# The first product of two mixture-of-experts stages, written out transposed, with its weights copied to fixed addresses

**Trace summary.** The page is one execution under the profiler, slowest core; times in us unless marked ns, Lnnn a source line. Parts: engine busy times, 40 slices in busy tenths (PEclk is TensorE's granted clock), DMA queues, the critical chain, the costliest instruction groups (busy, mean ns, idle before and its releaser), DMA issues. The chain is left out here.

```text
span 6750.9 us, 102298 instructions
## 1 busy us (share of the span) xinstructions
PE 5054.0 (75%) x25214; PEld 3518.2 (52%) x25467; DVE 4159.3 (62%) x9380; ACT 1486.9 (22%) x2787; POOL 3702.5 (55%) x3861
## 2 busy tenths in 40 slices
PE   6867777777777773799489997777767777666394
PEld 4535555555555543566344444655555555555263
DVE  5338999888888985224640003777777777665433
ACT  2213333333333322344123331000000000001131
POOL 4457777777777741402510004777777777773524
PEclk8978999888988885899799998888888888887697
DMA  4524444444444423322224443333333333332334
GB/s 154 182 79 109 112 112 112 112 112 112 112 112 112 112 82 109 110 73 90 83 107 160 163 163 127 109 108 109 108 108 108 108 109 108 104 105 85 106 120 139
DMA packets 359003, 767.47 MB, mean 114 GB/s; under 512 B 90626, under 2 KB 224672, under 8 KB 345568
## 3 DMA queue, kind: packets, MB, share of 16 engines
q0 software_dynamic: 173568, 487.39, 25.6%
q1 hardware_dynamic: 178256, 272.40, 11.7%
q10 hardware_dynamic: 7056, 6.43, 0.3%
HBM read 572.29 MB, written 208.31 MB: 116 GB/s over the span
## 5 line engine op out<-in xcount | busy, mean ns | idle before, releaser
L868 POOL DMA_INDIRECT rg_ring<-y_dram,src_at x1612 | 1537.2, 954 | 1192.0 <-POOLq L946 701.0
L868 POOL DMA_INDIRECT ga_ring<-h_dram,src_at x1612 | 1544.6, 958 | 506.9 <-issue 457.6
L1662 PE MATMUL rg_psS<-rg_ring,rg_hot_w 128*128 x4000 | 1150.4, 452 | 406.9 <-SPq L844 320.7
L1662 PEld LDWEIGHTS rg_psS<-rg_ring,rg_hot_w 128*128 128x128 f32 x4000 | 903.3, 231 | 651.8 <-issue 489.5
L1082 PE MATMUL ga_psS<-ga_msg,ga_hot 128*128 128x280 f32 x4000 | 1199.1, 456 | 43.5 <-DVE ga_msg L1222 36.6
L1082 PEld LDWEIGHTS ga_psS<-ga_msg,ga_hot 128*128 128x128 f32 x4000 | 853.8, 222 | 312.2 <-DVE ga_msg L1222 85.7
L1779 DVE TENSOR_SCALAR rg_hot_t<-rg_psB,pair_node,place 128x1024 bf16<-128x1024 f32 x253 | 338.3, 1337 | 615.9 <-PE rg_psB L955 615.9
L1471 PE MATMUL rr_psY<-rr_wr,rr_xt 128*128 128x512 f32 x1568 | 676.1, 594 | 2.6 <-DMA rr_xt<-x_dram 2.6
L1222 DVE SCALAR_TENSOR_TENSOR ga_msg<-ga_psW,ga_ring 128x2112 f32<-128x2112 f32 x251 | 587.3, 2340 | 0.0
L1471 PEld LDWEIGHTS rr_psY<-rr_wr,rr_xt 128*128 128x128 f32 x1568 | 298.7, 191 | 377.9 <-issue 374.5
L2154 POOL DMA_INDIRECT f_back_y<-yg_dram,f_pos x196 | 189.4, 967 | 549.7 <-DMA yg_dram<-f_y 378.7
(11 more groups left out here) (336 smaller groups left out, 6860.0 us busy)
## 6 DMA issues: line engine op xcount, KB each, us to landing
y_dram<-rr_big SPq DMA_DIRECT2D x98, 1024.0 KB, 3.8
f_x<-xg_dram SPq DMA_DIRECT2D x224, 128.0 KB, 2.1
yg_dram<-f_y SPq DMA_DIRECT2D x224, 128.0 KB, 1.7
ga_ring<-h_dram,src_at POOLq DMA_INDIRECT x1612
rg_ring<-y_dram,src_at POOLq DMA_INDIRECT x1612
xg_dram<-x SPq DMA_DIRECT2D x2, 6272.0 KB, 35.1
f_w<-L_ffn_W SPq DMA_DIRECT2D x16, 512.0 KB
h_dram<-op_row SPq DMA_DIRECT2D x49, 136.0 KB
```

The lines of the kernel that those rows point to most:

```text
L868: p.indirect_dma_start(ring[:, (g % R) * G + j, :], None, table, bass.IndirectOffsetOnAxis(ap=rows[:, g * G + j:g * G + j + 1], axis=0)).t ...
L1662: o = pe.matmul(psS[:, u % 2, 0:C], hot_w[:, u % 2, j, :], rows[:, j, :], start=j == 0, stop=j == G - 1)
```

**Old kernel.**

- median of three timed runs: 6764.62 us
- profiled execution, its own time: 6752.73 us
- profiled execution, its span from first to last instruction: 6750.9 us
- tile loop of layer 0, from its first transposition to the last result: 2736.2 to 3199.8 us
- tile loop of layer 1: 6345.9 to 6677.2 us
- mean granted TensorE clock: 0.875 of full

**Computes.**

```
for e in range(8):                                   # layer 0: 256 -> 512 -> 256, layer 1: 256 -> 256 -> 256
    h = gelu(tokens @ w1[e] + b1[e], approximate=False)
    y = h @ w2[e] + b2[e]
    out = out + combine[:, e:e+1] * y                # combine is zero but for the two chosen experts
```

**Modification.** The first product swaps its operands. Before, 128 token columns were stationary and 512 (or 256) weight columns moved, and the product came out with tokens on the partitions, to be transposed by four (or two) transpositions after bias and Gelu. Now blocks of 128x128 weights are stationary and the 128 tokens move, so that the product comes out with hidden features on the partitions, as the second product wants it.

- PE: `hide` has HC x KC matmuls (8 or 4) of 128 moving columns instead of KC = 2 of 512 or 256; `turn_h` is gone; `out(j)` stands in step j where `out(j-1)` stood. `hide` reads the weights from `now`, a buffer with two places at fixed addresses, and no longer loads the expert number. It waits for one more semaphore (`brought`).
- DVE: `bias_h` is gone. `bring(j+2)` copies the tile's whole w1 (128 x 1024 or 128 x 512 float32) from `w1` to `now`; it waits until the product of tile j has been made. `bias_y(j)` stands where `bias_y(j-1)` stood.
- ACT: Gelu reads PSUM and adds the bias, which is now one value per partition, in HC = 4 (or 2) instructions of 128 columns, and writes `hidt` itself. The copy of line 2185 is gone. ACT now loads the expert number to find the bias.
- Loading: b1 comes in as 128 x 32 (or 128 x 16) values, rearranged on the host, instead of as a row of 4096 (or 2048) values broadcast to 128 partitions. The number of loads is unchanged.

```diff
-        b1 = sb("b1", [P, NE * HID])
+        b1 = sb("b1", [P, NE * HC])
+        now = sb("now", [P, 2, KC * HID])
...
                 def curve(i, u):
-                    act.wait_ge(summed, done(i))
-                    act.nop()
-                    act.activation(hid[:, u % 2, :], hid[:, u % 2, :], ACT.Gelu).then_inc(curved, 1)
-
-                def turned_h(i, u):
-                    act.wait_ge(h_turned, done(i))
+                    e = expert(act, i)
+                    act.wait_ge(hidden, done(i))
                     act.wait_ge(outs, done(i - 2))
                     act.nop()
-                    act.copy(hidt[:, u % 2, :], psU[:, u % 2, 0:HID]).then_inc(h_back, 1)
+                    for q in range(HC):
+                        o = act.activation(hidt[:, u % 2, q * P:(q + 1) * P], psH[:, u % 2, q * P:(q + 1) * P], ACT.Gelu,
+                                           bias=b1[:, ds(e * HC + q, 1)])
+                    o.then_inc(curved, 1)
...
                 def hide(i, u):
-                    e = expert(pe, i)
+                    pe.wait_ge(brought, done(i))
                     pe.wait_ge(back, done(i))
-                    pe.wait_ge(summed, done(i - 2))
-                    for kc in range(KC):
-                        t = pe.matmul(psH[:, u % 2, 0:HID], xt[:, u % 2, kc * P:(kc + 1) * P],
-                                      w1[:, ds((e * KC + kc) * HID, HID)], start=kc == 0, stop=kc == KC - 1)
+                    pe.wait_ge(curved, done(i - 2))
+                    for q in range(HC):
+                        for kc in range(KC):
+                            t = pe.matmul(psH[:, u % 2, q * P:(q + 1) * P],
+                                          now[:, u % 2, kc * HID + q * P:kc * HID + (q + 1) * P],
+                                          xt[:, u % 2, kc * P:(kc + 1) * P], start=kc == 0, stop=kc == KC - 1)
                     t.then_inc(hidden, 1)
-
-                def turn_h(i, u):
...
                 def step(j, u):
                     turn_x(j + 2, u + 2)
                     hide(j + 1, u + 1)
-                    turn_h(j, u)
-                    if not is_first(j, 1):
-                        out(j - 1, u - 1)
+                    out(j, u)
...
-                def bias_h(i, u):
+                def bring(i, u):
                     e = expert(v, i)
-                    v.wait_ge(hidden, done(i))
-                    v.wait_ge(h_turned, done(i - 2))
-                    v.tensor_tensor(hid[:, u % 2, :], psH[:, u % 2, 0:HID], b1[:, ds(e * HID, HID)], ALU.add
-                                    ).then_inc(summed, 1)
+                    v.wait_ge(hidden, done(i - 2))
+                    v.tensor_copy(now[:, u % 2, :], w1[:, ds(e * KC * HID, KC * HID)]).then_inc(brought, 1)
...
                 def step(j, u):
-                    bias_h(j + 1, u + 1)
-                    if not is_first(j, 1):
-                        bias_y(j - 1, u - 1)
+                    if not isinstance(j, int) or j + 2 < NT:
+                        bring(j + 2, u + 2)
+                    bias_y(j, u)
```

More of the change, by code:

```diff
@@ L2071, in experts @@
         weights += [(w2v[:, e, :, :], rows_of(w2d[e])) for e in range(NE)]
-        weights += [(b1[:], b1d.rearrange("e h -> (e h)").partition_broadcast(P)),
+        weights += [(b1[:], b1d),
                     (b2[:], b2d.rearrange("e h -> (e h)").partition_broadcast(P))]
@@ L2080, in experts @@
         xt = sb("xt2", [P, 2, C])
-        hid = sb("hid", [P, 2, HID])
         hidt = sb("hidt", [P, 2, HID])
@@ L2086, in experts @@
         psH = c.enter_context(nc.psum_tensor(name + "psH", [P, 2, 512], F32))
-        psU = c.enter_context(nc.psum_tensor(name + "psU", [P, 2, 512], F32))
         psO = c.enter_context(nc.psum_tensor(name + "psO", [P, 2, 512], F32))
-        got, rowed, turned, back, hidden, summed, curved, h_turned, h_back, outs, y_made, mixed = (
-            sem(n) for n in ("got", "rowed", "turned", "back", "hidden", "summed", "curved", "h_turned", "h_back",
-                             "outs", "y_made", "mixed"))
+        got, rowed, turned, back, brought, hidden, curved, outs, y_made, mixed = (
+            sem(n) for n in ("got", "rowed", "turned", "back", "brought", "hidden", "curved", "outs", "y_made", "mixed"))
         sent, x_in, y_out, y_in = ([sem(f"{n}{u}") for u in range(4)] for n in ("sent", "x_in", "y_out", "y_in"))
@@ L2159, in _ @@
             def _(act):
-                start_at(act, BASE, back, curved, h_back)
+                start_at(act, BASE, back, curved)
                 if gamma is not None:
@@ L2189, in step @@
                     curve(j + 1, u + 1)
-                    turned_h(j, u)
                 turned_x(0, 0)
                 turned_x(1, 1)
+                act.wait_ge(loaded, 16 * len(weights))
                 curve(0, 0)
@@ L2195, in _ @@
                 curve(NT - 1, NT - 1)
-                turned_h(NT - 2, NT - 2)
-                turned_h(NT - 1, NT - 1)
             @block.tensor
             def _(pe):
-                start_at(pe, BASE, turned, hidden, h_turned, outs)
+                start_at(pe, BASE, turned, hidden, outs)
                 def turn_x(i, u):
@@ L2214, in hide @@
                 def hide(i, u):
-                    e = expert(pe, i)
+                    pe.wait_ge(brought, done(i))
                     pe.wait_ge(back, done(i))
-                    pe.wait_ge(summed, done(i - 2))
-                    for kc in range(KC):
-                        t = pe.matmul(psH[:, u % 2, 0:HID], xt[:, u % 2, kc * P:(kc + 1) * P],
-                                      w1[:, ds((e * KC + kc) * HID, HID)], start=kc == 0, stop=kc == KC - 1)
-                    t.then_inc(hidden, 1)
-                def turn_h(i, u):
[L2224 to L2229, removed]
+                    pe.wait_ge(curved, done(i - 2))
[4 more added lines that the diff above has]
+                                          xt[:, u % 2, kc * P:(kc + 1) * P], start=kc == 0, stop=kc == KC - 1)
+                    t.then_inc(hidden, 1)
                 def out(i, u):
                     e = expert(pe, i)
-                    pe.wait_ge(h_back, done(i))
+                    pe.wait_ge(curved, done(i))
                     pe.wait_ge(y_made, done(i - 2))
@@ L2251, in _ @@
                 hide(NT - 1, NT - 1)
-                turn_h(NT - 2, NT - 2)
-                out(NT - 3, NT - 3)
-                turn_h(NT - 1, NT - 1)
                 out(NT - 2, NT - 2)
@@ L2259, in _ @@
             def _(v):
-                start_at(v, BASE, rowed, summed, y_made, mixed)
+                start_at(v, BASE, rowed, brought, y_made, mixed)
                 def make_row(b, u):
@@ L2318, in _ @@
                 v.wait_ge(loaded, 16 * len(weights))
-                bias_h(0, 0)
+                bring(0, 0)
+                bring(1, 1)
                 in_fours(v, 0, NB - half, step_row)
@@ L2322, in _ @@
                 in_fours(v, late, late + half, step_mix)
-                in_fours(v, late + half, NT - 1, step)
-                bias_y(NT - 2, NT - 2)
-                bias_y(NT - 1, NT - 1)
+                in_fours(v, late + half, NT - 2, step)
+                for j in range(NT - 2, NT):
+                    step(j, j)
                 in_fours(v, half, NB, mix)
@@ L2444, in _layouts @@
             a = a.reshape(KC, P).T
+        if name in ("L0_ffn_b1", "L1_ffn_b1"):
+            a = a.reshape(-1, P).T
         if name == "L1_mix_Wkv":
```

**Estimate beforehand.** PE was taken to bound layer 0, DVE's instruction stream layer 1's special steps. Gains of 32 us in layer 0, 32 in layer 1 and 2 at each loop's end, together 68, took 6764.6 to 6696; range 6668 to 6730.

**Effect.** The edit saved 1.2% of the run time.

| | before | after |
|---|---|---|
| median of the timed runs, same chip | 6765.41 us (6763.64 to 6766.62, 4 runs) | 6682.91 us (6680.9 to 6687.88, 4 runs) |
| ratio | | 0.9879 (95%: 0.9862 to 0.9896) |
| profiled execution, its own time | 6752.73 us | 6684.31 us |

The change takes 82.5 us off; forecast were 68, and 6696. The time lies in the range of 6668 to 6730. A second set of runs of the changed kernel, on another chip, gave 6673.02 against 6753.06, again 0.9879 (0.9864 to 0.9894).

The account below looks back on a forecast made before the run.

Parts of the forecast that it names:

- hide and turn_h in layer 0: PE in layer 0: hide as 16 records of 0.11 us takes 1.76, turn_h's 0.44 goes; step 3.70, 0.40 less.
- Rival B: PE's hide: each short record waits for its weight load, layer 0's step 5.14, total 6875 us, slower; chance 0.05.
- PE's instruction stream: PE ahead of hide: the expert load goes and its 0.45 us gap with it; the load ahead of out is covered.
- The copy: DVE's bring: copy takes 0.76 us in layer 0, 0.44 in layer 1, beneath the expert load, costing nothing.
- DVE waits, layer 0's mixing "4.10 as now": DVE in layer 0's mixing: runs at its own pace, step stays 4.10 us, gain 0 over 25 steps.
- DVE waits, layer 1's special steps "as now": DVE in layer 1 with rows and mixing: its own pace keeps steps at 3.0 and 3.4 us, gain 0.
- Layer 1's plain step, 2.15: Layer 1's plain and end steps: DVE at 2.16 us, above PE's 1.97, sets 2.15; gains 25 and 7 us.
- ACT: ACT per step: 3.3 us at most against 3.70 in layer 0; 1.9 against 2.15 in layer 1, close.
- Rival A: Layer 1's plain step stays 2.6 to 2.7 us, held by DVE's and ACT's expert loads; gain 36, 6729; chance 0.13.
- C: Layer 1 with rows and mixing: PE idles more, its clock falls, 17 us lost; gain 51, 6714; chance 0.08.
- Ends: End of each layer's tile loop: the pipeline is a step shorter, 2 us gained each.
- Rival D: DVE quicker too: 98 special steps lose 0.15 us each, layer 1's plain reaches 1.97; gain 94, 6671; chance 0.14.

**Why the prediction was right, point by point.**

The sum was right in kind and low: three terms of DVE were 20 us too small, all on the same side, and the steps of layer 0 that PE sets gave 3 less than forecast. 68 + 20 - 3 = 85, beside the 84 of the profiles. The time lies in the range because it was wide enough for that.

- *hide and turn_h in layer 0*: right. Forecast 3.70, measured 3.73; the record costs 0.112 rather than 0.11. In the last 16 steps it was 3.97 before and is 3.72, so they gave 4 us and not 6. Rival B falls: its threshold was 0.135. The Trainium skill ("TensorE: Matmul & The Clock Gate", section "The mechanism") lets a weight load overlap matmuls in flight, by one of its sentences, only where it goes to other rows of the array, and by another also where it goes to a background weight buffer. The trace disagrees with the first and fits the second: PEld is busy for 156.5 of the 168.0 us of the plain stretch, with loads of all 128 rows, and PE for all of it; each load takes 0.19, and they follow one another at 0.112.
- *PE's instruction stream*: right in kind, a third too large, because the 0.45 were read from the longest step of four. The load ahead of hide is worth 0.33 in layer 1's plain step by two experiments; it is worth nothing in layer 0. The load ahead of out is covered.
- *The copy*: right. 0.69 and 0.43 (forecast 0.76 and 0.44), beneath the expert load; half of it gives under 2 us in the loops. The Trainium skill ("VectorE: DVE Perf Modes", section "The perf-mode tier table") puts float32 copies between SBUF tiles at two elements per cycle, and with the page's 0.96 GHz that is 0.52 ns per column, an estimate. The trace agrees: 0.26 for 512 columns more.
- *DVE waits, layer 0's mixing "4.10 as now"*: wrong, 3.91, some 5 us. DVE was as slow as PE because it waited for PE: 0.32 ahead of bias_y stand in the very row. Its own pace was under 4.10, and it takes part in a loop of waits over two steps, which the run with the copy a tile earlier and ahead of the mixing shows.
- *DVE waits, layer 1's special steps "as now"*: off by 0.15 and 0.09, 6 us. One wait less on DVE is 0.07 to 0.08 of it, as the extra wait shows; the rest of the 0.15 with rows goes with shorter loads of the expert number, and why they are shorter stays open.
- *Layer 1's plain step, 2.15*: the term that was most mis-sized. It came to 2.01, PE's 1.97 with 0.04 on top: 61 steps x 0.14 = 9 us. I took DVE's pace from one step of the stretch with rows and subtracted 0.88; but in that step the load ahead of the second bias_h took 554 ns, the longest of the stretch, where the median was 314. DVE's own pace there is 1.94, by the rows of the changed kernel. So it is close behind PE: the extra wait puts 0.05 on this step and the second copy 0.12.
- *ACT*: right, and easily. Its Gelus take 0.37, not 0.46, and PE waited for them once in both loops, 0.7 us. Rival A (2.6 would stay) is refuted, C too: the granted clock is 1.00 with PE busy 58.12 of 68.80 and 58.70 of 82.90 us.
- *Ends*: 2.1 and 1.8 us, forecast 2 each.
- *Rival D* had the right direction for all three DVE terms: it put 26 us on them, and by the steps they came to 19 (its 98 special steps take in the 24 of layer 0 with rows, which PE sets; 74 are left). It gave 94, the forecast 68, the runs 82.5.

**What to carry to other kernels.**

Read a step's gap from several steps in a row, as many as the loop unrolls, before it goes into a sum: here one of four was much longer. Where a step holds register-addressed operands, count the register loads per engine and step as work: one load less on PE was worth 0.33 us and one less on DVE 0.4 to 0.5 in each step that the engine sets, for a copy that hides beneath the load that is left. An engine whose step equals the bound's is not a second bound until its waits are read: the 0.3 us that it waited ahead of one operation was its slack. And where two engines wait by turns, look for the loop over several steps, and put the producer ahead of the side work in it.

**What the runs showed of the hardware.**

- A register load from SBUF with its register work, taken off DVE, shortens layer 1's special steps by 0.40 and 0.50 us, though the copy beside it grew by 256 columns.
- A wait that is already met costs DVE some 0.07 us, as long as DVE sets the step.
- In layer 1's plain stretch every fourth step is longer. Between PE's transpositions it is 3.1 instead of 2.5 to 2.7 us before, 2.8 instead of 2.2 with the load put back, and only 2.07 instead of 2.0 in the changed kernel, where it is 2.3 instead of 1.9 between two bias_y. With the copy a tile ahead the four are 1.95 to 2.01. The loop's branch stands once in four steps; on PE its three rows take 0.42 from the start of the first to the end of the last. That the branch is the cause was not tested. The longest of the three, with the load put back:

```profile
L1812 PEldq COMPARE_BRANCH  x11: 207/207/208, 6403.9 to 6498.4; - x11
```
